# Normalising layers 2 and 3 of a graph network in two parts, with the next layer started on the first part

## The diff under test

The norms behind layers 2 and 3 are computed in two parts: tiles 0 to 11 and 12 to 25 behind layer 2, tiles 0 to 23 and 24 to 25 behind layer 3. Behind layer 2 the first part's means, variances and roots are taken inside the loop over the groups, and its pairs of tiles are normalised in that loop, one per group from group 8 on. The PSUM banks of layer 2's last products are chosen so that banks 0 and 2, which layer 3 writes first, come free early. Three small products with vectors (`heads_vectors`) move from the seam into layer 3, behind its ninth tile, and the VectorE steps that use them move into layer 3. ScalarE runs a one-column square root before layer 2's copies. Behind layer 3 the first 24 tiles are normalised while the last block is still being multiplied, each once the block's product with the old tile is over.

```diff
@@ -354,11 +354,19 @@
         MIN_TILES = [t for t in range(TILES) if t not in RELU_TILES]
+        PART1, PART2 = 12, 24
         TURN1 = (4, 5, 6, 4, 5, 6, 7)
         def Z1(k):
-            return ps[:, (7, 0, 1, 2, 3, 4, 5)[k % NB], :].rearrange("p (a n) -> p a n", a=2)
+            return ps[:, Z1_BANKS[k], :].rearrange("p (a n) -> p a n", a=2)
+        Z1_BANKS = (7, 0, 1, 2, 3, 4, 5, 7, 1, 3, 4, 5, 6)
+        Z1_BEFORE = [max((j for j in range(k) if Z1_BANKS[j] == Z1_BANKS[k]), default=None) for k in range(GROUPS)]
         SUMS = 3
@@ -663,9 +671,9 @@
                     op = A_(yw[:, t], yw[:, t], ACT.Copy, accum_out=mn[:, t:t + 1])
                 op.then_inc(dot_done, 1)
-            def roots(layer):
-                act.wait_ge(mv_done, layer + 1)
-                A_(std[:, :], var[:, :], ACT.Sqrt, bias=epsc[:], scale=1 / F).then_inc(root, 1)
+            def roots(n, lo, hi):
+                act.wait_ge(mv_done, n + 1)
+                A_(std[:, lo:hi], var[:, lo:hi], ACT.Sqrt, bias=epsc[:], scale=1 / F).then_inc(root, 1)
             def turn_copy(n, b, bank, sums=None):
                 o_, w = BLOCKS[b]
@@ -692,7 +700,7 @@
                 copy_u(g)
                 if g >= 3:
                     dot(g - 3)
-            roots(0)
+            roots(0, 0, TILES)
             for g in range(GROUPS - 3, GROUPS):
                 dot(g)
@@ -751,6 +759,8 @@
                         op = A_(hb4[:, 2 * (k % 2) + tt], Z1(k)[:, tt, 0:F], ACT.Relu, scale=rz[:, 2 * k + tt:2 * k + tt + 1])
                     op.then_inc(z_out, 1)
+                A_(zf[:, 0:1], ones[:, 0:1], ACT.Sqrt)
                 act.wait_ge(small, XSB_READY)
                 for b, (o_, w) in enumerate(BLOCKS):
                     if b % 2 == 0:
@@ -760,14 +770,20 @@
                             relu_pair(b // 2 - 2)
                 for k in range(2, GROUPS):
                     relu_pair(k)
+                    if k == PART1 // 2 + 1:
+                        roots(1, 0, PART1)
             def layer2_and_root(general):
                 layer2(general)
-                roots(1)
+                if general:
+                    roots(1, 0, PART1)
+                roots(2, PART1, TILES)
             either(act, layer2_and_root, 1)
             for b, (o_, w) in enumerate(BLOCKS):
                 par = b % 2
+                if b == NB - 1:
+                    roots(3, 0, PART2)
                 act.wait_ge(ring_free, CHUNKS + R2 + (b + 1) * TILES)
                 ge(act, z2_done, b - 1)
                 if b == 0:
@@ -775,7 +791,7 @@
                     act.wait_ge(small, B2_READY)
                 A_(ub[:, par, 0:w], ps[:, par, 0:w], ACT.Copy)
                 A_(upb[:, par, 0:w], ps[:, 2 + par, 0:w], ACT.Copy).then_inc(u2_out, 1)
-            roots(2)
+            roots(4, PART2, TILES)
             def u3_copy(b):
@@ -899,7 +915,7 @@
                 node_cand(GROUPS - 2)
                 node_tanh(GROUPS - 1)
                 node_cand(GROUPS - 1)
-                roots(3)
+                roots(5, 0, TILES)
                 act.wait_ge(small, OUT_READY)
                 for t in range(OUT_VE, TILES):
                     A_(x[:, t], y[:, t], ACT.Identity, scale=rstd[:, t:t + 1], bias=diff[:, t:t + 1]).then_inc(x_rest, 1)
@@ -1038,22 +1054,24 @@
                     if t < TILES - 1:
                         op.then_inc(used1, 1)
                 for k in range(GROUPS):
-                    last = max(k // 2, k - 1 if k < NB else 0)
+                    last = max(k // 2, k - 1 if k < NB else 0, NB - 1 if k == GROUPS - 1 else 0)
                     pe.wait_ge(ut1, last // 2 + 1)
                     ge(pe, ut1_odd, (last + 1) // 2)
-                    if k >= NB:
-                        pe.wait_ge(z_out, 2 + GROUPS + k - NB + 1)
+                    if Z1_BEFORE[k] is not None:
+                        pe.wait_ge(z_out, 2 + GROUPS + Z1_BEFORE[k] + 1)
                     for tt in range(2):
                         t = 2 * k + tt
                         op = mm(Z1(k)[:, tt, 0:F + 1], lhsT=UT[:, t * P:(t + 1) * P], rhs=W1x[:], start=True, stop=True)
                     op.then_inc(z_done, 1)
             either(pe, layer2, 1)
-            pe.wait_ge(late_in, W_LATE)
-            for k in range(HEADS):
-                last = mm(ps[:, 6, 2 * k:2 * k + 2], lhsT=gWT[:, k], rhs=ga[:, k], start=True, stop=True)
-            last.then_inc(late_prod, 1)
+            def heads_vectors():
+                pe.wait_ge(late_in, W_LATE)
+                pe.wait_ge(z_out, 2 + 2 * GROUPS)
+                for k in range(HEADS):
+                    last = mm(ps[:, 6, 2 * k:2 * k + 2], lhsT=gWT[:, k], rhs=ga[:, k], start=True, stop=True)
+                last.then_inc(late_prod, 1)
             def after_layer2(negative):
@@ -1075,6 +1093,9 @@
                     for n, b, t, o_, w in chunks():
                         par = b % 2
+                        if negative and n == 0:
+                            heads_vectors()
                         if t == 0:
                             ge(pe, u2_out, b - 1)
                             if negative:
@@ -1094,6 +1115,8 @@
                                    stop=final and k == 1)
                         mm(ps[:, par, 0:w], lhsT=x[:, t], rhs=ring[:, t % CHUNKS, 0:w], start=first,
                            stop=final).then_inc(ring_free, 1)
+                        if n == 8 and not negative:
+                            heads_vectors()
                         if t == 4 and b:
                             product3(b - 1)
                     product3(NB - 1)
@@ -1430,27 +1453,30 @@
                     op = v.bn_stats(stats[:, 2 * g + tt], y[:, 2 * g + tt])
                 op.then_inc(st_done, 1)
-            def norm(layer):
-                ve.wait_ge(st_done, (layer + 1) * GROUPS)
-                a, b = stats[:, :, 1], stats[:, :, 4]
-                v.tensor_tensor(mean[:, :], a, b, ALU.add)
-                v.tensor_tensor(var[:, :], stats[:, :, 2], stats[:, :, 5], ALU.add)
-                step(v.tensor_tensor(diff[:, :], a, b, ALU.subtract))
-                v.tensor_scalar(mean[:, :], mean[:, :], 0.5, None, ALU.mult)
-                step(v.scalar_tensor_tensor(diff[:, :], diff[:, :], F / 4, diff[:, :], ALU.mult, ALU.mult))
-                v.tensor_tensor(var[:, :], var[:, :], diff[:, :], ALU.add).then_inc(mv_done, 1)
-                ve.wait_ge(root, layer + 1)
-                step(v.reciprocal(rstd[:, :], std[:, :]))
-                if layer == 3:
-                    step(v.scalar_tensor_tensor(diff, mean, -1.0, rstd, ALU.mult, ALU.mult))
-                    check(steps[0], OUT_READY)
-                for t in range(OUT_VE if layer == 3 else TILES):
-                    v.tensor_scalar(tile(x, t), tile(y, t), column(mean, t), column(rstd, t), ALU.subtract,
-                                    ALU.mult).then_inc(x_done, 1)
-                    if layer == 0:
-                        column_scores(t)
-                    if layer == 1 and t % 2:
-                        split_x(t // 2)
+            def variances(groups_done, lo, hi):
+                ve.wait_ge(st_done, groups_done)
+                a, b = stats[:, lo:hi, 1], stats[:, lo:hi, 4]
+                mean_, var_, diff_ = mean[:, lo:hi], var[:, lo:hi], diff[:, lo:hi]
+                v.tensor_tensor(mean_, a, b, ALU.add)
+                v.tensor_tensor(var_, stats[:, lo:hi, 2], stats[:, lo:hi, 5], ALU.add)
+                step(v.tensor_tensor(diff_, a, b, ALU.subtract))
+                v.tensor_scalar(mean_, mean_, 0.5, None, ALU.mult)
+                step(v.scalar_tensor_tensor(diff_, diff_, F / 4, diff_, ALU.mult, ALU.mult))
+                v.tensor_tensor(var_, var_, diff_, ALU.add).then_inc(mv_done, 1)
+            def inverse_roots(n, lo, hi):
+                ve.wait_ge(root, n + 1)
+                step(v.reciprocal(rstd[:, lo:hi], std[:, lo:hi]))
+            def norm_tile(t):
+                v.tensor_scalar(tile(x, t), tile(y, t), column(mean, t), column(rstd, t), ALU.subtract,
+                                ALU.mult).then_inc(x_done, 1)
+            def norm_pair(c):
+                norm_tile(2 * c)
+                norm_tile(2 * c + 1)
+                split_x(c)
             def split_x(c):
@@ -1505,7 +1531,11 @@
             for g in range(GROUPS):
                 finish0(g)
             statistics0(GROUPS - 1)
-            norm(0)
+            variances(GROUPS, 0, TILES)
+            inverse_roots(0, 0, TILES)
+            for t in range(TILES):
+                norm_tile(t)
+                column_scores(t)
             def faint_row():
@@ -1620,15 +1650,30 @@
                     inverse(k)
                     if k >= 2:
                         finish1(k - 2)
+                    if k == PART1 // 2 + 1:
+                        variances(GROUPS + PART1 // 2, 0, PART1)
+                    if k == PART1 // 2 + 2:
+                        inverse_roots(1, 0, PART1)
```

(43 more changed lines are left out.)

## The program it belongs to

```python
x = _layernorm(x + _L0_gnn_ref(x, adj, ...))   # layer 1: normalised adjacency
x = _layernorm(x + _L1_gnn_ref(x, adj, ...))   # layer 2: attention, relu(softmax(scores) @ (x @ W))
x = _layernorm(x + _L2_gnn_ref(x, adj, ...))   # layer 3: pos @ x, neg @ x and adj @ x, then weights
x = _layernorm(x + _L3_gnn_ref(x, adj, ...))   # layer 4: GRU cells and three attention heads

def _layernorm(x, axis=-1, eps=1e-05):
    m = jnp.mean(x, axis=axis, keepdims=True)
    v = jnp.var(x, axis=axis, keepdims=True)
    return (x - m) / jnp.sqrt(v + eps)
```

## Where the time went without the edit

| what | value |
|---|---|
| time, median of 3 runs (lowest to highest) | 1465.62 us (1462.94 to 1467.64) |
| the profiled execution: its time, its span | 1466.58 us, 1465.0 us |
| TensorE matmuls busy | 1349.4 us (92%) |
| VectorE busy | 906.4 us (62%) |
| ScalarE busy | 538.4 us (37%) |
| GpSimd busy | 194.7 us (13%) |
| TensorE's share of the chain that ended last | 83% |
| mean granted TensorE clock | 0.964 |

### One profiled run, no edit

One profiled execution on the slowest core, in us unless ns is written; L12 is line 12 of the kernel. 1 busy time (PEld: TensorE's weight loads), 2 busy tenths in 40 slices (PEclk: granted clock), 3 DMA queues, 4 the chain that ended last, 5 costly groups with the idle time before them and its releaser, 6 DMA issues.

```text
span 1465.0 us, 11467 instructions
## 1 busy us (share of the span) xinstructions
PE 1349.4 (92%) x4222; PEld 679.3 (46%) x4222; DVE 906.4 (62%) x1178; ACT 538.4 (37%) x459; POOL 194.7 (13%) x211
## 2 busy tenths in 40 slices
PE   3887887899979999998999999999999999999994
PEld 1333334344444444454655454644445444544541
DVE  4778777888864000102116363699978987898566
ACT  4343434867730000000111001455564556455333
POOL 0000002000020000001000000134521254122111
PEclk9999997999989999999889999999999999999997
DMA  9999992000027666657447339698876987688201
GB/s 380 428 421 427 418 380 85 0 0 0 0 102 195 193 194 194 187 148 257 134 157 233 110 108 328 223 361 325 307 283 239 334 311 281 247 329 308 95 0 49
DMA packets 78003, 321.29 MB, mean 219 GB/s; under 512 B 8684, under 2 KB 20587, under 8 KB 61035
## 3 DMA queue, kind: packets, MB, share of 16 engines
q1 hardware_dynamic: 77931, 320.40, 60.9%
HBM read 316.94 MB, written 3.43 MB: 219 GB/s over the span
## 4 chain that ended last, share of the span: by engine, by line
PE 83%; DMA 9%; DVE 4%; ACT 1%; issue 1%; SPq 0%; POOL 0%; ACTq 0%; DVEq 0%; POOLq 0%
PE ps L1282 29%; PE ps L1130 10%; PE ps L1095 10%; PE ps L1035 9%; DMA ring<-in_adjR 9%; PE ps L960 6%; PE ps L1089 5%; PE ps L1192 2%; PE ps L1302 1%; PE ps L1264 1%; PE ps L1111 1%; PE ps L1303 1%; PE ps L1072 1%; PE ps L1112 1%; PE ps L1151 1%; PE ps L1139 1%
## 5 line engine op out<-in xcount | busy, mean ns | idle before, releaser
L1282 PE MATMUL ps<-arena,x 128*128 128x512 f32 (+1 forms) x1092 | 438.9, 562 | 2.9 <-ACT shared L865 1.6
L1282 PEld LDWEIGHTS ps<-arena,x 128*128 128x128 f32 x1092 | 206.1, 190 | 231.4 <-issue 225.2
L858 ACT ACTIVATE arena<-arena,bench 128x3328 f32<-128x3328 bf16 x78 | 239.8, 3075 | 193.4 <-PE ps L1282 181.1
L960 PE MATMUL ps<-ring,bench 128*128 128x512 f32 (+1 forms) x364 | 168.2, 606 | 52.2 <-DMA ring<-in_adjR 50.1
L1916 DVE TENSOR_TENSOR arena<-arena,ring 128x3328 f32<-128x3328 f32 x51 | 184.9, 3625 | 26.5 <-ACT arena L858 25.9
L1095 PE MATMUL ps<-ring,x 128*128 128x512 f32 (+1 forms) x364 | 176.6, 567 | 0.0
L1130 PE MATMUL ps<-ring,x 128*128 128x512 f32 (+1 forms) x364 | 155.1, 582 | 3.7 <-DVE x L1448 3.7
L960 PEld LDWEIGHTS ps<-ring,bench 128*128 128x128 f32 x364 | 69.8, 203 | 129.5 <-issue 92.9
L1637 DVE SCALAR_TENSOR_TENSOR bench<-b,cols,ps 128x128 f32<-128x128 f32 x26 | 7.3, 343 | 189.0 <-PE ps L1072 189.0
L640 POOL TENSOR_TENSOR ring<-ring,nid 128x128 f32<-128x128 f32 x51 | 88.9, 1742 | 204.0 <-DMA ring<-in_adjR 204.0
L1130 PEld LDWEIGHTS ps<-ring,x 128*128 128x128 f32 x364 | 71.0, 197 | 77.4 <-issue 68.6
(11 more groups left out here) (288 smaller groups left out, 1430.1 us busy)
## 6 DMA issues: line engine op xcount, KB each, us to landing
ring<-in_adjR SPq DMA_DIRECT2D x77, 1664.0 KB, 8.8
ring<-in_adjB SPq DMA_DIRECT2D x312, 256.0 KB, 3.0
arena<-in_adjR SPq DMA_DIRECT2D x27, 1664.0 KB, 8.5
shared<-in_adj SPq DMA_DIRECT2D x7, 1664.0 KB, 13.4
es<-in_adj SPq DMA_DIRECT2D x7, 1664.0 KB, 13.4
xT<-in_adj SPq DMA_DIRECT2D x6, 1664.0 KB, 13.5
y<-in_adj SPq DMA_DIRECT2D x6, 1664.0 KB, 13.4
ring<-in_adjB SPq DMA_DIRECT2D x52, 128.0 KB, 2.2
```

Of the source, the lines that this page charges most:

```text
L858: A_(E[n % 3], below[n % 3], ACT.Exp, bias=tt_[:, t * HEADS + k:t * HEADS + k + 1], scale=-WIN).then_inc(e_exp, 1)
L960: op = mm(ps[:, b, 0:w], lhsT=scaled[:, t % 4], rhs=turned_tile[t % 2][:, o_:o_ + w], start=(t == 0), stop=(t == TILES - 1))
L1282: last = mm(ps[:, b, 0:w], lhsT=x[:, t], rhs=E[n % 3][:, o_:o_ + w], start=(t == 0), stop=(t == TILES - 1))
```

## Measured

New time over old: 0.9961, so close to no change.

| | kernel before | kernel after |
|---|---|---|
| median time | 1465.46 us | 1459.48 us |
| lowest to highest, 8 runs each | 1462.83 to 1467.64 us | 1456.72 to 1461.23 us |
| profiled execution, span | 1465.0 us | 1456.9 us |
| mean granted TensorE clock | 0.964 | 0.967 |

The ratio is 0.9961 with a 95% interval of 0.9946 to 0.9975: 6.0 us faster, with 3.7 to 7.9 us inside the interval. The forecast was 1456.6 us, a gain of 9.0 us.

The account below looks back on a forecast made before the run. At both seams VectorE's norm, with TensorE idle, then TensorE's clock were taken to bound the kernel. Terms 3.7 + 1.9 + 4.4 - 1.0 = 9.0 us took 1465.6 to 1456.6 us, range 1451.5 to 1462.5 us.

Parts of the forecast that it names:

- faster by over 0.3%: Whole kernel: chance 0.83, against 0.13 for within 0.3% and 0.04 for slower by over 0.3%.
- The wait behind layer 3: Between layers 3 and 4: TensorE's 3.75 us wait for the first normalised tile goes, returning about 3.7 us.
- The clock behind that wait: Layer 4's start: half of 3.9 us at granted clock 0.56, about 1.9 us, comes back as the wait goes.
- Feeding the earlier start: Layer 4's start: DMA, which moved 287 GB/s at share 0.88 under full clock, should still feed TensorE.
- The start of layer 3: Behind layer 2: layer 3 starts near 430.2 instead of 434.65, a gain of 4.4 us.
- The path to the first split: Behind layer 2: from group 5's addition near 425.7, statistics, variances, root and one pair's norm and split take some 4 us.
- The vector products on TensorE's path: In layer 3: the moved vector products now cost TensorE about 1 us.
- The slow clock behind layer 2: Layer 3's start: a wait of some 4 us stays, so the slow clock after it stays.
- The way to a slower kernel that the forecast feared most: Layer 3's first block: norm pairs delay reciprocals, TensorE waits at low clock, costing some 17 us; ends near 1474 us.

## Afterwards

### Why the prediction was right on the sign and too high on the gain

The main cause of the measured gain is the seam between layers 3 and 4. With the norm there in two parts and nothing else changed, the kernel took 1458.91 us against 1464.9 us for the kernel before in the same comparison, 6.0 us less; the whole change took 1459.48 us against 1465.46 us, also 6.0 us less. In the traces the stretch from the last block's weight products to the end of layer 4's first block fell from 29.19 to 23.48 us. The change was forecast at 1456.6 us, a gain of 9.0 us, with a range of 1451.5 to 1462.5 us that holds the measured time. Of its three outcomes the likeliest, faster by over 0.3%, came with 0.39%, though the interval of 0.25 to 0.54% reaches below 0.3%.

- **The wait behind layer 3 (forecast 3.7 us): right.** TensorE used to wait 3.75 us for the first normalised tile. Now layer 4's first product follows the weight products with no wait, since 24 tiles are normalised while the last block is multiplied.
- **The clock behind that wait (forecast 1.9 us): right.** Before, the granted clock was 0.56 for 3.9 us after the wait, most of it at the 1.2 GHz level. Without the wait it is 1.00 over the whole block, which takes 22.48 us instead of 24.28 us. Wait and clock together gave 5.71 us where 5.6 us were forecast. No run took the wait away without the slow clock, so the split between the two is read from the traces alone.
- **Feeding the earlier start: right.** The DMA queues delivered 303 GB/s in that block, and none of the gain was lost to missing tiles of adj.
- **The start of layer 3 (forecast 4.4 us, measured 1.34 us): the step that failed.** The forecast let layer 3 begin as soon as the first pair of tiles was normalised and split, 11.05 us behind the first product of layer 2's end. The split did end after 11.03 us. But TensorE began only after 14.16 us. It had ended layer 2's products, had to leave the branch that holds layer 2 and enter the next, and stood still for 6.4 us. With these two branches taken out of TensorE's program, it began after 11.09 us, 0.05 us behind the split. The wait also began later than the forecast had it: the products ended 428.30 - 420.56 = 7.74 us behind their start instead of 6.46 us, as the new choice of PSUM banks let the last of them wait for ScalarE's relu (0.84 and 0.16 us in the trace). Since the 6.4 us follow the products, this 1.28 us is part of the 3.1 us that were missed; that is an estimate from the traces, as no run had the old banks. Taking the two branches out of the kernel before moved nothing there: layer 3 began after 15.53 us instead of 15.50 us, since there the norm of all tiles ended last. The change took away the longer of two waits that ran side by side, and the shorter one was left. It stood in the trace of the kernel before, as 5.93 us that TensorE waited for nothing that the profile names, in front of the three vector products.
- **The path to the first split: right in total, in part by luck.** From the addition of group 5 (425.7) to 430.2 the forecast had "some 4 us", which is 4.5 us in its sum, and 4.5 us were measured. About 1.0 us of them was not priced: two VectorE steps ran longer beside GpSimd's additions, one of the variance steps by 0.53 us (0.71 against 0.18 us) and the first pair's norm by 0.49 us (1.09 against 0.60 us).
- **The vector products on TensorE's path (forecast 1.0 us of loss, measured 0.6 us).** Layer 3's tiles start 1.29 us apart; the two around the vector products start 448.97 - 447.10 = 1.87 us apart.
- **The slow clock behind layer 2 (forecast: stays as it is).** It became shorter. TensorE had 5.85 us at a granted clock of 0.50 before, behind a gap of 9.05 us that held only the vector products, and 4.20 us at 0.50 after, behind an idle gap of 6.4 us. At the lower level half of a stretch is lost, so this returned (5.85 - 4.20) / 2 = 0.8 us by estimate. With it the terms of layer 2's seam, 1.34 - 0.6 + 0.8 = 1.5 us, come close to the 1.62 us that the traces show there.
- **The way to a slower kernel that the forecast feared most: its mechanism came, its price did not.** The forecast let norm pairs in VectorE's queue delay the additions until TensorE waits between pairs, at a price of some 17 us. Norm pairs did hold up the additions on GpSimd: 13 of them took 9.84 us before, and from 422.54 to 439.61 us after, 17.1 us. A pair of tiles came every 2.16 us, where 2 us were assumed. TensorE needs 2.58 us for the two tiles, so it was fed: between pairs TensorE's rows show no such wait.

The terms as measured are 5.7 us behind layer 3 and 1.6 us behind layer 2, together 7.3 us, inside the 3.7 to 7.9 us of the timed interval. The 1.6 us are read from traces alone; in the timed runs the gain is 6.0 us with that part and without it. With the branches gone as well, the kernel took 1455.42 us, 0.9937 of the kernel before, where the forecast stood at 0.9939. That closeness is in part luck: layer 3 then began 4.4 us earlier, as forecast, but the stretch from the first product of layer 2's end to the last block's weight products fell from 248.24 to 243.20 us, 5.0 us instead of the forecast 3.4 us, where the vector products cost less and the stretch at the lower clock became shorter too (4.03 us at a granted clock of 0.58).

For the branch the Trainium skill has a rule that the forecast did not use. "Runtime: NRT & Kernel Launch", section "Instruction fetch mechanics", says that a taken branch whose target is not in the two pages at hand stops the engine until a transfer has brought the target page. The traces agree as far as they go: queue q8 moved 2 packets of instructions with 0.03 MB in the 6.4 us of the changed kernel, and none in the 3.4 us of the kernel without the branches. That the branches caused the 6.4 us is shown by taking them out; that loading instructions is what fills this time is argued. How much of it is the transfer itself, and how much its waiting behind the ring's transfers, was not tried.

### What to carry to other kernels

A wait that is to be removed can hide a second one that ran beside it, as VectorE's norm hid the branches here. Before pricing the first, list everything that the waiting engine still has to do before it can start, its own program flow included, and look for idle time put down to "issue" in front of an unimportant instruction. A named releaser that was done some microseconds earlier (3.1 us here) is no releaser; then take out one candidate at a time. Where a stage's end can be normalised while its last product still runs, the wait can go and the slow clock behind it as well; here 3.75 us and 1.8 us (24.28 against 22.48 us).

### What the runs showed of the hardware

Leaving layer 2's branch cost TensorE 5.93 us in the kernel before and 5.95 us in the kernel with the layer 3 part alone. Leaving it and entering the next without work between cost 6.42 us. In straight code there was no such wait: the vector products followed layer 2's last product at once, and the changed kernel's layer 3 began 0.05 us behind its input.

Some of VectorE's instructions became longer where GpSimd's additions ran at the same time. In the kernel after, the cast of a pair to 16 bits took 0.70 us when it began inside an addition and 0.29 us when it did not:

```profile
427.88 0.71 DVE L1463 TENSOR_TENSOR cols<-stats 128x12 f32<-128x12 f32 x1
...
430.84 0.29 DVE L1485 CAST shared<-x 128x256 f16<-128x256 f32 x1
...
432.41 0.73 POOL L612 TENSOR_TENSOR y<-bench,x 128x256 f32<-128x256 f32 x1 [1.69 <-ACT bench L759]
432.59 0.70 DVE L1485 CAST shared<-x 128x256 f16<-128x256 f32 x1
```

The addition ended at 433.14 and the cast 0.15 us later. The first row, a short step of the variances that took 0.18 us where no addition ran (at 441.22), ended at 428.59, 0.04 us behind the end of another addition at 428.55. Two instructions of different length that both end just behind an addition fit waiting for the other engine better than running slower; no run tested it further. The Trainium skill, "SBUF — State Buffer", section "Who interferes with whom", says that a cast and an instruction of GpSimd can need the same pair of ports, and that the later one is then blocked until the earlier one ends. The 0.70 us agree with that.
